# The residual as an identity product on TensorE instead of a VectorE sum

## What was changed

TensorE multiplies the 128 x 128 fp32 identity with `x[:, tok]` (256 fp32 columns) into the out bank, between the bias products and the projection's products, for 12 stages and two token tiles. VectorE's sum in the bank is left out in the first 11 stages; in the last stage its place is taken by a copy of the bank to `x`. VectorE's waits on the sum and on ScalarE's copy go with it. In the first stage TensorE waits for `x` to be loaded.

```diff
             for tok in range(TT):
 
-                sp.wait_ge(x_summed, COLLECTED[name_of("A", last, 0, tok)])
+                sp.wait_ge(x_summed, COLLECTED[name_of("A", last, 0, tok)] - TT * (len(STAGES) - 1))
                 sp.dma_start(out[tok * P:(tok + 1) * P, :], x[:, tok]).then_inc(out_written, 16)
...
                         nc.tensor.matmul(out_view(st, tok), select[:, st.index:st.index + 1].to_broadcast([ROWS, P]),
                                          bias16[:, part], start=part == 0,
                                          stop=False)
+                    if st.index == 0:
+                        pe.wait_ge(x_in, 16)
+                    nc.tensor.matmul(out_view(st, tok), ident[:], x[:, tok], start=False, stop=False)
...
             def add_out(st, tok):
 
                 name = out_name(st, tok)
-                if st.index:
-                    dve.wait_ge(x_copied, COPIED[name_of("A", STAGES[st.index - 1], 0, tok)])
                 dve.wait_ge(product_made, made(name))
                 g = out_view(st, tok)
-                nc.vector.tensor_tensor(g if st.following else x[:, tok], g, x[:, tok], ALU.add).then_inc(x_summed, 1)
-                if st.following:
+                if not st.following:
+                    nc.vector.tensor_copy(x[:, tok], g).then_inc(x_summed, 1)
+                else:
                     n = COLLECTED[name_of("A", st, 0, tok)]
-                    dve.wait_ge(x_summed, n)
                     stats(tok, g)
                     mean_var(tok, TT + n)
```

## The program it belongs to

```python
def _L2_xcond_ref(x, c, text_embed, ...):
    ...
    h1 = _modulate(_ln(x), sh_msa, sc_msa)
    ...
    x = x + (out @ W_proj + b_proj)
    h2 = _modulate(_ln(x), sh_x, sc_x)
    ...
    x = x + (out @ W_out + b_out)
    h3 = _modulate(_ln(x), sh_mlp, sc_mlp)
    hidden = jax.nn.gelu(h3 @ W_fc1 + b_fc1, approximate=True)
    x = x + (hidden @ W_fc2 + b_fc2)
    return x
```

## Baseline

| | |
|---|---|
| Time, median of 3 runs | 423.84 us (423.09 to 435.54) |
| The profiled execution's own time | 424.94 us |
| Its span, slowest core | 423.1 us (all cores 415.8 to 423.1) |
| Busy: PE, DVE, ACT, POOL | 355.7, 320.3, 293.6, 171.1 us |
| The chain that ended last, by engine | PE 36%, DVE 31%, POOL 10%, ACT 10%, issue 8%, DMA 2% |

### Profiler output for the unedited kernel

One profiled execution on the slowest core, in us unless ns is written; L12 is line 12 of the kernel. 1 busy time (PEld: TensorE's weight loads), 2 busy tenths in 40 slices (PEclk: granted clock), 3 DMA queues, 4 the chain that ended last, 5 costly groups with the idle time before them and its releaser, 6 DMA issues.

```text
span 423.1 us, 11345 instructions; the slowest of 8 cores (415.8 to 423.1 us)
## 1 busy us (share of the span) xinstructions
PE 355.7 (84%) x4260; PEld 262.5 (62%) x4260; DVE 320.3 (76%) x758; ACT 293.6 (69%) x729; POOL 171.1 (40%) x116
## 2 busy tenths in 40 slices
PE   0999788979889898888997977988878978887787
PEld 0585456756668686667875955456655654655556
DVE  2689999978974668999786557799765558987852
ACT  1667789356897998884765575488695767956853
POOL 1699746864388599752000066200060440000010
PEclk9999999999999999999999898699898999999999
DMA  6982651711567556461000025400030000000000
GB/s 151 298 258 85 216 185 50 194 58 51 164 200 225 162 161 191 150 225 52 4 2 0 3 69 182 149 3 0 4 100 3 0 2 2 2 2 2 1 3 25
DMA packets 11780, 38.40 MB, mean 91 GB/s; under 512 B 1303, under 2 KB 2768, under 8 KB 11728
## 3 DMA queue, kind: packets, MB, share of 16 engines
q1 hardware_dynamic: 11728, 37.69, 28.9%
HBM read 37.42 MB, written 0.26 MB: 89 GB/s over the span
## 4 chain that ended last, share of the span: by engine, by line
PE 36%; DVE 31%; POOL 10%; ACT 10%; issue 8%; DMA 2%; SPq 0%; DVEq 0%; POOLq 0%; ACTq 0%
PE bank L582 8%; PE bank L584 7%; PE bank L583 7%; DVE turned L1152 7%; DVE neg_max L1344 6%; POOL ff_w L1535 5%; PE bank L660 4%; PE bank L813 3%; ACT probs L1059 3%; PE bank L782 2%; DVE heads L1367 2%; POOL self_w L1535 2%; POOL cross_w L1535 2%; DMA ident<-in_ident 2%; DVE mod_raw L1387 2%
## 5 line engine op out<-in xcount | busy, mean ns | idle before, releaser
L1059 ACT ACTIVATE probs<-bank,neg_max 128x256 f32<-128x256 f32 (+1 forms) x256 | 82.9, 409 | 24.9 <-DVE neg_max L1344 21.9
L1557 POOL TENSOR_TENSOR rstd<-var_eps,minus_half 128x1 f32<-128x1 f32 x24 | 13.1, 548 | 151.0 <-DVE var_eps L1164 149.4
L1152 DVE TENSOR_TENSOR turned<-bank,turned 128x512 f16<-128x512 f32 (+1 forms) x96 | 63.4, 681 | 9.2 <-ACT turned L1070 8.5
L813 PE MATMUL bank<-ident,probs 128*128 128x128 f32 (+1 forms) x384 | 56.8, 279 | 6.4 <-ACT probs L1059 3.8
L1070 ACT CAST turned<-bank 128x512 f16<-128x512 f32 (+1 forms) x96 | 54.3, 600 | 10.7 <-PE bank L813 10.3
L1344 DVE TENSOR_REDUCE neg_max<-bank 128x2 f32<-128x512 f32 (+1 forms) x96 | 56.5, 612 | 4.3 <-PE bank L782 2.3
L1535 POOL TENSOR_TENSOR self_w<-staging,self_w 128x1024 f16<-128x1024 f32 x18 | 38.9, 2163 | 33.7 <-ACT self_w L927 32.8
L813 PEld LDWEIGHTS bank<-ident,probs 128*128 128x128 f32 (+1 forms) x384 | 42.1, 143 | 16.7 <-ACT probs L1059 8.9
L1535 POOL TENSOR_TENSOR cross_w<-staging,cross_w 128x1024 f16<-128x1024 f32 (+1 forms) x21 | 43.8, 2084 | 15.6 <-ACT cross_w L927 14.5
L1535 POOL TENSOR_TENSOR ff_w<-staging,ff_w 128x1024 f16<-128x1024 f32 x18 | 38.5, 2142 | 23.1 <-ACT ff_w L927 21.5
L660 PE MATMUL bank<-zeros 128*128 128x512 f16 x166 | 47.4, 422 | 0.0
(11 more groups left out here) (203 smaller groups left out, 1121.4 us busy)
## 6 DMA issues: line engine op xcount, KB each, us to landing
staging<-in_w SPq DMA_DIRECT2D x58, 512.0 KB, 4.8
staging<-in_mod_w SPq DMA_DIRECT2D x11, 512.0 KB, 4.6
x<-in_x SPq DMA_DIRECT2D x1, 256.0 KB, 2.8
staging<-in_w SPq DMA_DIRECT2D x1, 256.0 KB, 3.0
out_dram<-x SPq DMA_DIRECT2D x2, 128.0 KB, 1.7
cond<-in_cond SPq DMA_DIRECT2D x1, 128.0 KB, 5.4
cos_t<-in_cos_t SPq DMA_DIRECT2D x1, 128.0 KB, 6.8
sin_t<-in_sin_t SPq DMA_DIRECT2D x1, 128.0 KB, 7.0
```

Source lines behind the costliest of these rows:

```text
L813: last = nc.tensor.transpose(bank(name)[0:n, i * P:(i + 1) * P], probs[:, ring, i * n:(i + 1) * n], ident[:])
L1059: last = nc.scalar.activation(probs[:, n % PROBS, r * w:(r + 1) * w], bank(name, k)[:, r * w:(r + 1) * w], ACT.Exp, bias=neg_max[:, n % 4, ...
L1152: return nc.vector.tensor_tensor(o, src, high, ALU.subtract)
L1557: nc.gpsimd.tensor_tensor(rstd[:, tok:tok + 1], var_eps[:, tok:tok + 1], minus_half[:, 0:1], ALU.pow).then_inc(rstd_made, 1)
```

## A guess before measuring

No single engine was taken to bound the kernel, but a chain of waits through TensorE, VectorE and others. 423.8 - 4.6 (sums removed) + 4.4 (products added) = 423.6 us, range 420.0 to 426.8.

## Timing with the edit

The kernel now needs 1.0% more time.

The changed kernel takes 429.03 us (median of 4 runs, 428.32 to 429.51), 1.0101 times the kernel before (95% interval 1.0059 to 1.0144): about 4 us slower, where 423.6 us was forecast. The kernel before stands at 424.41 us in this comparison (median of 4 runs); one of them, 435.54 us, was a slow execution, and the ratios here compare fast ones alone. In a second set of runs the changed kernel took 428.53 us beside 424.70 us for the kernel before, a ratio of 1.0100 (1.0055 to 1.0145).

A forecast was written before the change was run, and what follows sets the result against it.

The forecast's parts named there:

- The work moves from one engine to another at nearly the same price, in places where the chain holds one or the other equally often.: Whole kernel, VectorE's sums against TensorE's products: 4.6 us off and 4.4 us on, nearly cancelling.
- The relief, ten sums on the chain at 0.46 us, 4.6 us.: VectorE at stage ends: of 22 vanishing sums ten lie on the chain, each 0.44 us plus 0.02 us issue.
- The product's price, 0.44 us.: TensorE: each new fp32 product costs 0.44 us per 256 columns, read from two calls of 512 columns; 24 make 10.6 us.
- Ten of the 24 places lie on the chain, and elsewhere the product costs nothing.: TensorE at the bias products: ten products cost about 4.4 us; the others run in waits or replace idle time.
- The last stage.: Last stage: two of the ten paid products lie there; the 0.42 us sum becomes a copy at the same price.
- The prediction's strongest alternative: Products fall into TensorE's waits, VectorE's relief shortens attention exchanges: 4.6 us and some other 5 us off, about 417 us.
- the 4.4 us forecast: TensorE's added cost on the chain: about ten new products at 0.44 us each.
- the gain of 0.2 us that was forecast: Whole kernel: 4.6 us removed against 4.4 us added, from 423.8 to 423.6 us; within 2% had chance 0.94.

## Looking back

### Why the prediction was wrong

The measured cause in one sentence: the new product holds TensorE 0.53 us in 24 places and cost 6.1 us, while the sums' removal alone gave 2.3 us, so that the kernel went from 424.7 to 422.4 us without the sums and to 428.5 us with the product put in, on the same chip.

- **"The work moves from one engine to another at nearly the same price, in places where the chain holds one or the other equally often."** This is the step that failed. The mechanism, a cost on TensorE against a relief on VectorE, was right; both terms of the sum were mis-sized, and both errors went the same way.
- **The relief, ten sums on the chain at 0.46 us, 4.6 us.** With the sums taken out and nothing put in, the kernel took 422.4 us beside 424.7 us: 2.3 us (ratio 0.9941, 0.9913 to 0.9968). Between first normalisations, on cores with the same time at half clock, it gave 0.8 us in layer 3's self-attention and 0.5 us in layer 2's feed-forward stage, but 0.2 us in layer 1's cross-attention and nothing in layer 0's feed-forward stage. The next path behind a row of the chain may be only a little shorter than the row; that this is the reason in each of the poor places is argued from the times, not shown. Taken in the other order the relief looks larger and the cost too: with the product already in (433.7 us, the sums kept), removing the sums gave 5.2 us, of which 1.8 us come from a VectorE subtraction that a delay of half a microsecond had made wait for GpSimd; the kernel with the sums kept also had a lower mean clock, 0.970 against 0.974.
- **The product's price, 0.44 us.** It was read from two fp32 products of twice the columns and divided down. Here one product delays the projection by 0.53 us; a second one put right behind it adds 0.43 us, so 0.44 us fits an fp32 product in a row of such products, and not a single one among fp16 products. Ten places at 0.53 instead of 0.44 us make 0.9 us.
- **Ten of the 24 places lie on the chain, and elsewhere the product costs nothing.** Some did cost nothing, but 6.1 / 0.53 = 11.5 of the places were paid on balance, and the chain of the changed kernel holds 14 to 17 of them, where it held 9 to 11 before. So some places off the chain had less slack than the product's hold. That is another 0.8 us.
- **The last stage.** Both its products were counted on the path and are: from its first normalisation to the end, cores that stay at full clock take 21.3 us where they took 20.2 to 20.3 us, about twice 0.53 us. The copy costs what the sum did, 0.42 us.
- **The other side.** The prediction's strongest alternative was a gain, to 417 us. The side on which the time came out, a loss from the same two terms sized the other way, was left to a range that ended at 426.8 us.

Together: 2.3 us of relief that did not come, and 1.7 us more cost than the 4.4 us forecast, make the 4 us between the gain of 0.2 us that was forecast and the loss of 3.8 us. The granted clock explains little of it: on the same chip the mean span of a core rose by 3.6 us, from 419.5 to 423.1 us, while the mean clock over cores and executions stayed at 0.974 to 0.975. What it did to the slowest core alone, whose clock was 0.963 against 0.971 before, was not separated; ten extra products of zeros raised the mean to 0.978 and left the time at 428.54 us, but those products seem to have cost time of their own.

That the hold is the cause, and not the presence of one more instruction or its place, is shown by its size. In place of the identity product, nothing gave 422.4 us, an fp16 product that delays the projection 0.12 us gave 423.65 us, the fp32 product with 0.53 us gave 428.53 us, and two fp32 products with 0.965 us gave 436.81 us, some 1.8 us of which are that late VectorE subtraction. In one stretch of layer 1, where no core ran at half clock and three of the 24 places lie, the four kernels took 38.09, 38.44, 39.67 and 40.96 us: each time three times the hold above the kernel with nothing put in, within 0.03 us.

### What to carry to other kernels

Moving work from one engine to another is not a trade of durations. What leaves the chain gives its own length only as far as the next path behind it is that much shorter; what enters another engine's queue costs wherever the slack there is shorter than its hold, also where the chain did not run before. Price a small operation by the distance between the starts of its neighbours, and, before a change that both removes and adds, run each half by itself: two kernels, with the sum alone out and the product alone in, show how large each term is. The halves need not add up: here they came to -2.3 and +9.0 us alone and +3.8 us together.

### What the hardware showed

- A VectorE subtraction of two SBUF tensors (96 x 154) that takes 0.30 us took 2.12 to 2.18 us in every one of the 17 core traces in which it began 0.1 to 0.2 us behind a GpSimd subtraction of 128 x 1024, and ended 0.17 us after it (all eight cores with the product added and the sum kept, all eight with two products, one with the fp16 product). In the changed kernel it happened on one core of the sixteen profiled, with 1.67 us for a later start. The Trainium skill, "SBUF — State Buffer", section "SBUF: two separate sides", states that a VectorE operation with two SBUF inputs and a GpSimd operation that reads SBUF take an exclusive lock on the shared port pair, and that the one that starts second waits for the whole instruction; these traces agree. Where the subtraction's start fell near the very end of GpSimd's, 0.12 us before it by the trace, it still took 0.30 us. So a delay of 0.5 us on one engine turned into some 1.8 us on another, which is part of the 9.0 us that the product cost with VectorE's sum kept.
- An fp32 product of 256 columns holds TensorE longer behind fp16 products (0.53 us) than behind another fp32 product with the same weights (0.43 us). The load of the identity takes mostly 186 to 190 ns in each of a product's two records, in the second product too; the load of an fp16 product in the same place takes mostly 95 to 96 ns. Where the difference of 0.1 us comes from was not tried.
